# A selective scan with drives turned further ahead, h sampled in 4 of 16 states and y copied by two engines

**Profile.** One profiled execution on the slowest core, in us unless ns is written; L12 is line 12 of the kernel. 1 busy time (PEld: TensorE's weight loads), 2 busy tenths in 40 slices (PEclk: granted clock), 3 DMA queues, 4 the chain that ended last, 5 costly groups with the idle time before them and its releaser, 6 DMA issues. The chain is left out here.

```text
span 2523.6 us, 32844 instructions
## 1 busy us (share of the span) xinstructions
PE 2083.0 (83%) x12165; PEld 1471.6 (58%) x12165; DVE 1583.8 (63%) x3061; ACT 1070.8 (42%) x1713; POOL 654.9 (26%) x758
## 2 busy tenths in 40 slices
PE   6999898793699978969866799999789988482885
PEld 4666566582223325857732789889765643352574
DVE  5554454326677745731175889889766758758575
ACT  3443322111366653411037688878632236312340
POOL 2554221121322103012100778778102200000100
PEclk9998998797899997969988899999899989695896
DMA  4000202143854400034311000000301000000001
GB/s 121 2 2 4 101 1 100 56 166 98 125 71 62 44 8 16 1 114 160 115 50 50 1 1 1 1 1 1 113 27 38 1 1 0 0 9 22 1 1 40
DMA packets 88819, 108.91 MB, mean 43 GB/s; under 512 B 14367, under 2 KB 79788, under 8 KB 87629
## 3 DMA queue, kind: packets, MB, share of 16 engines
q1 hardware_dynamic: 81678, 96.28, 14.8%
q0 software_dynamic: 2880, 7.48, 0.8%
q10 hardware_dynamic: 4096, 2.97, 0.4%
HBM read 79.70 MB, written 27.00 MB: 42 GB/s over the span
## 5 line engine op out<-in xcount | busy, mean ns | idle before, releaser
L3798 DVE TENSOR_TENSOR_SCAN l2s_h<-l2w_aw,l2s_b_ps 128x512 f32<-128x512 f32 x256 | 303.7, 1211 | 38.6 <-PE l2s_b_ps L3738 31.1
L3931 ACT ACTIVATE g_xn<-l2s_c_ps,l2s_bc 128x512 f32<-128x512 f32 x256 | 174.6, 685 | 69.8 <-PE l2s_c_ps L3715 69.8
L591 DVE TENSOR_REDUCE l1at_nm<-l1at_s 128x1 f32<-128x512 f32 x256 | 162.0, 684 | 66.7 <-PE l1at_s L441 65.8
L3738 PE MATMUL l2s_b_ps<-g_ident,l2w_aw 128*128 128x128 f32 x1024 | 156.6, 276 | 35.0 <-POOL l2w_aw L3907 34.2
L691 ACT ACTIVATE g_xn<-l1at_s 128x512 f32<-128x512 f32 x256 | 143.5, 598 | 85.0 <-PE l1at_s L465 84.3
L3715 PE MATMUL l2s_c_ps<-g_ident,l2s_h 128*128 128x128 f32 x1024 | 156.0, 275 | 12.5 <-DVE l2s_h L3798 7.3
L3727 PE MATMUL l2s_big<-g_ident,g_xn 128*128 128x128 f32 x1024 | 153.6, 273 | 5.1 <-ACT l2w_aw L3944 5.1
L3922 ACT ACTIVATE l2w_aw<-l2s_dt,l2w_A 128x1024 f32<-128x1024 f32 x128 | 146.1, 1144 | 0.0
L3738 PEld LDWEIGHTS l2s_b_ps<-g_ident,l2w_aw 128*128 128x128 f32 x1024 | 121.1, 142 | 37.5 <-POOL l2w_aw L3907 29.5
L3904 POOL TENSOR_SCALAR l2w_aw<-l2s_dtu,l2s_bc 128x512 f32<-128x512 f32 x128 | 89.2, 714 | 168.1 <-POOLq L3248 135.3
L3715 PEld LDWEIGHTS l2s_c_ps<-g_ident,l2s_h 128*128 128x128 f32 x1024 | 116.9, 141 | 25.8 <-issue 11.6
(11 more groups left out here) (862 smaller groups left out, 4745.4 us busy)
## 6 DMA issues: line engine op xcount, KB each, us to landing
l1f_w<-in_L_ffn_w_dram SPq DMA_DIRECT2D x16, 1024.0 KB, 6.5
l0f_w<-L_ffn_experts_inter_dram SPq DMA_DIRECT2D x7, 1024.0 KB, 5.3
l0f_w<-n_L_ffn_experts_out_dram SPq DMA_DIRECT2D x7, 1024.0 KB, 10.3
l1at_qs<-l1at_parts SPq DMA_DIRECT2D x18, 256.0 KB, 9.6
l1at_ks<-l1at_parts SPq DMA_DIRECT2D x18, 256.0 KB, 20.9
expert_rows<-g_zeros SPq DMA_DIRECT2D x1, 4096.0 KB, 12.4
rows<-g_xn SPq DMA_DIRECT2D x8, 512.0 KB, 9.7
l0f_back<-expert_rows SPq DMA_DIRECT2D x8, 512.0 KB, 8.6
```

Source lines behind the costliest of these rows:

```text
L591: V.tensor_reduce(nm[:, s % 2, qts[0]:qts[-1] + 1, r], s1[:, u % 3, 0:len(qts) * KEYS].rearrange("p (q k) -> p q k", k=KEYS), AX, ALU.max, ...
L3738: ins = nc.tensor.transpose(w_ps[:, g % 2, tb * P:(tb + 1) * P], wT[:, i % 2, tb, k * P:(k + 1) * P], ident[:])
L3798: V.tensor_tensor_scan(out=h_all[:, i % 2, k, :], data0=dA[:, i % 2, k, :], data1=w_ps[:, (C4 * i + k) % 2, :], initial=0.0, op0=ALU.mult, ...
L3931: E.activation(hCT[:, tb, :], t_ps[:, r % 2, :], ACT.Copy, scale=bc[:, b, tb, NST + n:NST + n + 1]).then_inc(t_read, 1)
```

**Timings so far.**

| what | us |
| --- | --- |
| median of 3 runs (2513.71 to 2516.02) | 2514.37 |
| the profiled execution, its own time | 2525.37 |
| its span in the trace | 2523.6 |
| VectorE scans (L3798), 256 of mean 1.211 | 303.7 busy |
| VectorE idle just before them | 38.6 |
| first scan starts | 1401.3 |
| last scan starts | 1780.8 |
| TensorE busy from 1590 to 1685 | 88.5 of 95 |
| VectorE busy from 1590 to 1685 | 85.2 of 95 |

**Task.**

```python
def step(h, inp):
    dt_t, B_t, C_t, u_t = inp
    dA = jnp.exp(jnp.clip(dt_t[:, :, None] * A, -20.0, 0.0))
    dB_u = jnp.clip(dt_t[:, :, None] * B_t[:, None, :] * u_t[:, :, None], -10.0, 10.0)
    h = jnp.clip(h * dA + dB_u, -100.0, 100.0)
    y = jnp.einsum('bdn,bn->bd', h, C_t)
    return (h, y)
...
dt = jnp.clip(jax.nn.softplus(jnp.einsum('blo,eo->ble', dt_raw, W_dt) + b_dt), 0.0001, 10.0)
A = -jnp.exp(jnp.minimum(A_log, 5.0))
y = _selective_scan(u, dt, A, Bp, Cp)
mu = jnp.mean(y, axis=-1, keepdims=True)
var = jnp.mean(jnp.square(y - mu), axis=-1, keepdims=True)
yn = (y - mu) * jax.lax.rsqrt(var + LN_EPS) * ln_g + ln_b
y = (yn + D_param * u) * jax.nn.silu(z)
return jnp.einsum('ble,de->bld', y, W_out)
```

**Change tried.** Four things. A drive block is turned one entry of `uses` earlier, ahead of the turn of h, and dt*u of the next batch is turned after state 11 in place of 13. The largest |h| is taken in states 0 to 3 of each batch only; for the others the flag is raised by a lower bound of dt's raw value, from the largest and smallest raw rows that VectorE reduces while the inputs are made, and by a bound on A. The four blocks of y are copied out of PSUM by VectorE (two, after block 1 of state 1) and ScalarE (two).

```diff
@@ -3293,6 +3294,7 @@
          "xc_ready", "z_ready", "z_done", "z_stored", "conv_step", "conv_ready", "u_ready", "xd_ready", "xd_copied", "split_step", "split_read", "dt_ps_ready",
          "pre_ready", "soft_step", "soft_ready", "dt_ready", "dt_kept", "ct_ready", "ct_copied"))
     a_ready, first_made, turned, turned_copied = (G.sem(n) for n in ("a_ready", "first_made", "turned", "turned_copied"))
+    ends_read = G.sem("ends_read")
     h = T["h"]
 
     @block.tensor
@@ -3320,6 +3322,8 @@
             pe.wait_ge(xd_copied, b + 1)
             if b >= 2:
                 pe.wait_ge(pre_ready, b - 1)
+                if not exact:
+                    pe.wait_ge(ends_read, b - 1)
             nc.tensor.matmul(b_ps[:, b % 2, :], c["ones"][NX - 1:NX, :], xd[NX - 1:NX, :], start=True, stop=True).then_inc(dt_ps_ready, 1)
             for tb in range(QT):
                 ins = nc.tensor.transpose(c_ps[:, b % 2, tb * NR:(tb + 1) * NR], xd[0:NR, tb * P:(tb + 1) * P], c["ident"][0:NR, 0:NR])
@@ -3381,6 +3385,11 @@
             dve.wait_ge(dt_ready, b + 1)
             V.tensor_scalar(to, to, 1e-4, 10.0, ALU.max, ALU.min).then_inc(dt_kept, 1)
 
+        def read_ends(b):
+            dve.wait_ge(pre_ready, b + 1)
+            V.tensor_reduce(T["ends"][:, 0, b:b + 1], b_ps[:, b % 2, :], AX, ALU.max)
+            V.tensor_reduce(T["ends"][:, 1, b:b + 1], b_ps[:, b % 2, :], AX, ALU.min).then_inc(ends_read, 1)
+
         def first_product():
             dve.wait_ge(dt_kept, 1)
             V.tensor_tensor(h[:, 0], dt[:, 0], u[:, 0], ALU.mult).then_inc(first_made, 1)
@@ -3401,16 +3410,22 @@
             convolve(1)
             if exact:
                 split(0)
+            else:
+                read_ends(0)
             convolve(2)
             if exact:
                 split(1)
+            else:
+                read_ends(1)
             add_parts(0)
             convolve(3)
             if exact:
                 split(2)
                 split(3)
             else:
+                read_ends(2)
                 first_product()
+                read_ends(3)
             for b in range(1, BATCH):
                 add_parts(b)
         program()
@@ -3643,13 +3658,14 @@
     DI, NST, TAPS, C4, NX = dims
     u_all, dt_all, dtu, h_all, bc = (T[n] for n in ("u", "dt", "dtu", "h", "bc"))
     dA, wT, loose = T["aw"][:, 0:2], T["aw"][:, 2:4], T["aw"][:, 4]
-    STRIDE = 6
+    STRIDE, SAMPLED = 6, 4
+    CHECKS = BATCH * SAMPLED
     turned_dtu = (dtu[:], xn[:, 0:8, :].rearrange("p a b -> p (a b)").rearrange("p (n t) -> p n t", t=DI))
     hCT = xn[:, 8:16, :].rearrange("p a b -> p (a b)").rearrange("p (n t) -> p n t", t=DI)
     N = BATCH * NST
     w_made, clipped, w_turned, dA_ready, h_ready, t_ready, t_read, acc_done, y_copied, product, checked = (G.sem(n) for n in (
         "w_made", "clipped", "w_turned", "dA_ready", "h_ready", "t_ready", "t_read", "acc_done", "y_copied", "product", "checked"))
-    Y_AT, DTU_AT = 1, 13
+    Y_AT, DTU_AT = 1, 11
     uses = []
     for i in range(N):
         uses += [("h", i, tb) for tb in range(QT)]
@@ -3665,7 +3681,7 @@
 
     yT, d_ps, y_all = acc, w_ps, dt_all
     done, gate = h_all, xn[:].rearrange("p a b -> p (a b)").rearrange("p (b c t) -> p b c t", b=2, c=C4)
-    D_PAR, LN_G, LN_B = 2, 3, 4
+    B_DT, D_PAR, LN_G, LN_B, W_DT = 1, 2, 3, 4, 5
     st = T["parts"][:, 0:TILES * 6].rearrange("p (t n) -> p t n", n=6)
     mean, rstd, tmp = (T["parts"][:, (6 + n) * TILES:(7 + n) * TILES] for n in range(3))
     step, var_ready, std_ready, stats_ready, skip_ready, normed, yT_ready, mixed, gated, delta_ready, x_added, gate_even, gate_odd = (G.sem(n) for n in (
@@ -3745,11 +3761,9 @@
             if final and tb == 0:
                 gather(r - 2)
                 gather(r - 1)
-            if kind == "h" and tb and C4 * (i + 1) + tb < C4 * N:
-                turn_drive(C4 * (i + 1) + tb)
+            if kind == "h" and C4 * (i + 1) + tb + 1 < C4 * N:
+                turn_drive(C4 * (i + 1) + tb + 1)
             turn(r)
-            if kind == "h" and tb == QT - 1 and C4 * (i + 2) < C4 * N:
-                turn_drive(C4 * (i + 2))
             if r >= 2 and not final:
                 gather(r - 2)
 
@@ -3799,9 +3813,18 @@
                                  op0=ALU.mult, op1=ALU.add).then_inc(h_ready, 1)
 
         def check(i):
+            if i % NST >= SAMPLED:
+                return
             dve.wait_ge(h_ready, scanned(i, C4 - 1))
             V.tensor_reduce(hmax[:, i:i + 1], h_all[:, i % 2, :, 0:SEQ:STRIDE], mybir.AxisListType.XY, ALU.max,
                             apply_absolute_value=True).then_inc(checked, 1)
+
+        def copy_out(b):
+            dve.wait_ge(acc_done, QT * NST * (b + 1))
+            if b + 1 < BATCH:
+                dve.wait_ge(t_ready, use_of["dtu", b + 1, QT - 1] + 1)
+            for k in range(C4 // 2):
+                V.tensor_copy(loose[:, k], acc[:, k, :]).then_inc(y_copied, 1)
 
         def next_product(i):
             b, k = i // NST + 1, i % NST - 8
@@ -3815,10 +3838,13 @@
             if i:
                 check(i - 1)
             scan(i, 1)
+            if i % NST == 1 and i > NST:
+                copy_out(i // NST - 1)
             scan(i, 2)
             next_product(i)
             scan(i, 3)
         check(N - 1)
+        copy_out(BATCH - 1)
 
         def statistics(p):
             b0, b1 = PARTS[p]
@@ -3838,7 +3864,7 @@
             V.scalar_tensor_tensor(out=mean[:, lo:hi], in0=mean[:, lo:hi], scalar=-1.0, in1=rstd[:, lo:hi], op0=ALU.mult, op1=ALU.mult).then_inc(stats_ready, 1)
 
         def watch():
-            dve.wait_ge(checked, N)
+            dve.wait_ge(checked, CHECKS)
             ch.step(V.tensor_reduce(flag_f[:, 0:1], hmax[:], AX, ALU.max))
             V.tensor_scalar(flag_f[:, 1:2], flag_f[:, 0:1], H_SEEN, None, ALU.is_gt).then_inc(bad, 1)
 
@@ -3882,7 +3908,19 @@
         ch = Chain(dve, step)
         ch.step(V.tensor_reduce(flag_f[:, 0:1], A[:], AX, ALU.max, apply_absolute_value=True))
         ch.step(V.tensor_scalar(flag_f[:, 0:1], flag_f[:, 0:1], 1.99, 1e35, ALU.is_gt, ALU.mult))
-        ch.step(V.tensor_copy(hmax[:, BATCH * NST * 2:], flag_f[:, 0:1]))
+        ends, low = T["ends"], T["parts"][:, 9 * TILES:9 * TILES + C4 * 2].rearrange("p (n c) -> p n c", n=2)
+        least = T["parts"][:, 9 * TILES + 2 * C4:9 * TILES + 2 * C4 + 3]
+        ch.step(V.tensor_reduce(least[:, 0:1], ends[:, 0], AX, ALU.max))
+        ch.step(V.tensor_reduce(least[:, 1:2], ends[:, 1], AX, ALU.min))
+        for n in range(2):
+            ch.step(V.scalar_tensor_tensor(out=low[:, n], in0=cols[:, W_DT], scalar=least[:, n:n + 1], in1=cols[:, B_DT], op0=ALU.mult, op1=ALU.add))
+        ch.step(V.tensor_reduce(least[:, 2:3], low, mybir.AxisListType.XY, ALU.min))
+        ch.step(V.tensor_scalar(least[:, 2:3], least[:, 2:3], DT_RAW_MIN, 1e35, ALU.is_lt, ALU.mult))
+        ch.step(V.tensor_tensor(flag_f[:, 0:1], flag_f[:, 0:1], least[:, 2:3], ALU.add))
+        ch.step(V.tensor_reduce(least[:, 2:3], A[:, SAMPLED:], AX, ALU.max))
+        ch.step(V.tensor_scalar(least[:, 2:3], least[:, 2:3], -A_MIN, 1e35, ALU.is_gt, ALU.mult))
+        ch.step(V.tensor_tensor(flag_f[:, 0:1], flag_f[:, 0:1], least[:, 2:3], ALU.add))
+        ch.step(V.tensor_copy(hmax[:, BATCH * NST:], flag_f[:, 0:1]))
         statistics(0)
         watch()
         affine(0)
@@ -3940,7 +3978,7 @@
             act.wait_ge(acc_done, QT * NST * (b + 1))
             if b + 1 < BATCH:
                 act.wait_ge(t_ready, use_of["dtu", b + 1, QT - 1] + 1)
-            for k in range(C4):
+            for k in range(C4 // 2, C4):
                 E.copy(loose[:, k], acc[:, k, :]).then_inc(y_copied, 1)
 
         for i in range(2):
@@ -4168,6 +4206,7 @@
 
 EXP_M20 = 2.0611536224385579e-09
 H_SEEN = 49.9
+DT_RAW_MIN, A_MIN = -1.4, 0.48
 
 
 def mixture_rows(nc, S, c):
```

More of the change, by code:

```diff
@@ L3226, in selective_scan @@
         woutT = S.sb("woutT", [P, C4, DM])
-        hmax = S.sb("hmax", [P, BATCH * NST * 2 + 1])
+        hmax = S.sb("hmax", [P, BATCH * NST + 1])
+        ends = S.sb("ends", [P, 2, BATCH])
         flag_f, flag = S.sb("flag_f", [P, 2]), S.sb("flag", [P, 1], I32)
@@ L3236, in selective_scan @@
             h=[P, 2, C4, SEQ], rs=[P, SEQ]).items()}
-        T["aw"] = parts.aw
+        T["aw"], T["ends"] = parts.aw, ends
         T["dA"], T["w"] = T["aw"][:, 0:3], T["aw"][:, 3:5]
```

**Outcome.** The kernel now needs 1.0% less time.

The kernel takes 2486.24 us (2484.18 to 2493.81 in 4 runs) against 2515.19 us for the kernel before (2513.71 to 2523.22 in 4 runs). The ratio is 0.9898, with a 95% interval from 0.9871 to 0.9926: 19 to 32 us less.

A forecast was written before the change was run, and what follows sets the result against it. VectorE was taken to bound runs of states before the change, TensorE after it. Terms -14 - 10 - 1 + 6 + 1 = -18 us, cut to -16 for waits, gave 2498.5 us, 8 in 10 between 2488 and 2509.

The forecast's parts named there:

- What sets the end of a state: Runs of states in the old kernel: VectorE sets the 5.53 us pace, four scans 4.92 us and a check 0.78 us.
- a state held at 5.53 us by drives that wait for scans: Failure case: each drive waits for a scan two blocks back, copy stalls TensorE, only end costs remain: 2521 us.
- TensorE as the new limit: States without a check: VectorE falls to 4.75 us, TensorE's twelve groups of 0.436 us need 5.23 us.
- The size of the states' gain: 48 states without their check: each gains 5.53 - 5.23 = 0.30 us, 14 us in all.
- the products hold the drives back: Batch transitions: the four products, with VectorE's half of the copy, delay drives; some 25 us of waits, 10 us counted back.
- The changes of batch: Three batch transitions: earlier dt*u turn lets GpSimd start the next batch in time; 10 us gained of some 25 us waits.
- The checked states: Four checked states per batch: drives one block ahead give TensorE slack, gaining 1 to 2 us.
- The end: After the last scans: VectorE's wait, copies and ten tiny steps start statistics 7 us later, about 6 us lost before the norm.
- The reductions over dt's raw rows: Eight reductions on VectorE fall into its idle time and cost at most 1 us.
- The 2 us taken off for further waits between TensorE and VectorE: Whole sum: some gain likely lost to waits between the two engines, so -18 us became -16.

**Why the prediction was right or wrong.**

The forecast was faster, with 2498.5 us and a range from 2488 to 2509; the kernel came out 1.0% faster, with 2486.2 us, just below the range (0.9898 of the 2514.4 us that the forecast started from is 2488.7, at its lower edge). The direction was right. The gain was under-rated: 16 us forecast, 20.9 us seen in the trace of the stage, 19 to 32 us by the timed ratio. That it came so near is in part luck, as the first step below failed.

- **What sets the end of a state.** The forecast held VectorE to be the limit of the kernel before, filled by four scans and a check of the largest |h|, and gave the gain of the states to the missing checks. This step failed. With three quarters of the checks taken from the kernel before and nothing else changed, the scans took 379.4 us against 379.5, and VectorE's waits rose from 31.1 to 64.4 us. What closed a state was a ring: the scans of blocks 2 and 3 on VectorE, then on TensorE a turn of h, a gather, the turn of drive block 1, another turn of h and gather, and the turn of drive block 2, for which the next scan of block 2 waits. The check lay beside it and only filled a wait, and VectorE was not quite full either: its row of four scans hides 0.13 us of idle time ahead of the scan of block 2. The sum did not suffer because the change removed the checks and shortened the ring at once; for the missing checks alone the same reckoning gives 14 us, and 0.2 us were measured.
- **The main cause of the measured gain** is the order of the drives, one block ahead of the turns of h, together with the missing checks. Drive block 1 no longer stands behind a turn of h and a gather, so these two groups of 0.44 us leave the ring. That makes it about 5.53 - 0.87 = 4.66 us, an estimate from these rows, shorter than the 5.24 us that TensorE's own work takes. With the old order put back into the changed kernel the scans took 372.2 us against 353.0, and the time 2513.9 us, that of the kernel before; with all checks put back, they took 375.3 us, and the time 2515.2 us. The forecast gave the order 1 to 2 us; it is worth 19.2 us where the checks are gone, and no gain of it shows where they all stay. The forecast did name a state held at 5.53 us by drives that wait for scans, but as a way for the changed kernel to fail, and not as what already held the kernel before.
- **TensorE as the new limit.** Forecast: 5.23 us a state from the distance of its groups; measured 5.24. Right.
- **The size of the states' gain.** Forecast 14 us, counted as 48 x 0.30. Measured: 8.1 us in 26 plain states and 9.1 us in the 12 that make the next batch's products. The forecast had the products hold the drives back; in fact they were in the old ring (6.00 us a state) and fit into VectorE's spare time in the new one (5.24 us). That term was under-rated.
- **The changes of batch.** Forecast 10 us; measured 11.6 us in state 15, less 5.1 us in state 13, and 3.6 us in states 0, 1 and 3, so 10.1 us. With dt*u turned after state 13 as before, the changed kernel lost 10.8 us in the scans, so the cause that the forecast gave, GpSimd starting the next batch in time, holds. This share and that of the order overlap and do not add up.
- **The checked states.** A gain of 1 to 2 us was forecast; the 11 of them away from a change of batch lost 0.8 us in all (most 5.60 us against 5.53), because in the new order a check lies inside another ring, one that ends with the buffer of h.
- **The end.** Forecast a loss of 6 us on the path to the norm; measured 13.51 - 8.15 = 5.4 us. With all copies on ScalarE again the norm started 7.33 us after the last gather, so 6.2 us of delay go with VectorE's wait for the last gather and the copies behind it. Right. In the scans the split saved only 1.5 us: without it the time from the first scan to VectorE's first step on the normed y was 378.2 us against 382.9, so the split copy is a loss of 4.7 us.
- **The reductions over dt's raw rows.** Forecast at most 1 us; the stretch they lie in took 110.0 us with and without them. The 2 us taken off for further waits between TensorE and VectorE did not show.

That a full-looking engine need not be the limit can be read from the trace before any run. Two rows of TensorE, from the timeline of the kernel before:

```profile
1536.95 0.42 PEld L3715 LDWEIGHTS l2s_c_ps<-g_ident,l2s_h 128*128 128x128 f32 x4 [0.30 <-issue]
...
1537.88 0.60 PE L3738 MATMUL l2s_b_ps<-g_ident,l2w_aw 128*128 128x128 f32 x4
```

TensorE idles 0.30 us until the last scan of a state has ended, and the check (1537.87 to 1538.65) runs while TensorE turns drive block 1. The Trainium skill, in Perfetto Trace Analysis under Optimization Strategy, says to take the gaps of the engine that one is optimizing and to find what instruction ends each of them. This case agrees: the gap to look at was TensorE's 0.30 us ahead of the first turn of h, which makes up the distance from 5.24 to 5.53 us, not VectorE's busy row.

**What to carry to other kernels.**

An engine with hardly any idle time may still only be filling a wait: before its work is cut, follow one period around from an instruction to its successor and see which instructions are on that ring and which lie beside it. Where two rings are of nearly the same length (here 5.53 us in the old order of the drives, 5.60 us with a check in the new one, over a floor of 5.24), neither of two changes gains anything in a plain state without the other, so they have to be tried as a pair. A wait put ahead of independent work on an engine that runs its instructions in order delays that work by the whole wait, as the split copy did at the end with 5.01 us for the last gather.

**What the runs showed of the hardware that was not expected.**

An elementwise product of two operands in SBUF on VectorE (dt*u of the next batch) and GpSimd's drive steps slow each other. GpSimd's rows in the kernel after, two states with and one without such a product:

```profile
1546.67 3.09 POOL L3942 TENSOR_SCALAR l2w_aw<-g_xn,l2s_bc 128x512 f32<-128x512 f32 x4 [0.16 <-PE l2s_b_ps L3754]
...
1551.91 3.09 POOL L3942 TENSOR_SCALAR l2w_aw<-g_xn,l2s_bc 128x512 f32<-128x512 f32 x4 [0.16 <-PE l2s_b_ps L3754]
...
1557.15 2.69 POOL L3942 TENSOR_SCALAR l2w_aw<-g_xn,l2s_bc 128x512 f32<-128x512 f32 x4 [0.16 <-PE l2s_b_ps L3754]
```

GpSimd's four drive steps took 3.09 us beside VectorE's product and 2.69 us without it, 0.4 us more, though scans run beside them all the time. A check beside a step does not do this: in the kernel before such a step took 0.69 us, the same as without one. With all checks put back a GpSimd step was already running when the product began, and the product itself became longer, as its source line shows (ns, smallest, median and largest):

```profile
L3832 DVE TENSOR_TENSOR l2w_aw<-l2s_dt,l2s_u x12: 998/1008/1019, 1447.0 to 1657.4; 128x512 f32<-128x512 f32 x12
```

In the kernel after, the same product takes 665 to 667 ns. The Trainium skill, in SBUF — State Buffer under SBUF: two separate sides, describes a port pair that VectorE and GpSimd lock in turn, and counts a VectorE operation with two SBUF inputs among those that take it, against a GpSimd operation that reads SBUF. These rows agree, and the GpSimd step that met the product ended 0.56 us after it, in the kernel after as in the one with all checks; the scan reads one of its operands from PSUM. Here GpSimd had slack, and the 0.4 us cost nothing: these states took 5.24 us like the others.
